# Layer-0 attention masks as a 0/1 multiply on VectorE in place of identity matmuls

### Which function is being tuned?

```python
def sdpa(q, k, v, mask):
    scores = einsum('bhqd,bhkd->bhqk', q, k) / np.sqrt(HD)
    scores = where(mask, scores, -1e30)
    return einsum('bhqk,bhkd->bhqd', softmax(scores), v)

def global_latent_attn(...):                 # 16 query heads, 4 kv heads
    causal = i[:, None] >= i[None, :]
    return merge_heads(sdpa(q, k, v, causal)) @ wo

def local_gqa_attn(...):
    diff = i[:, None] - i[None, :]
    mask = (diff >= 0) & (diff < 32)
    return merge_heads(sdpa(q, k, v, mask)) @ wo

x = hidden
x = x + global_latent_attn(rmsnorm(x, norm1_w), ...)
x = x + local_gqa_attn(rmsnorm(x, norm2_w), ...)
```

### What was edited?

The mask products are gone, and the scores are one matmul each. VectorE turns the two loaded masks into 0/1 tiles in float32 once, and then multiplies the exponentials in the ring by them in place: in the global stage the first 128 queries of each of a diagonal set's four heads (two multiplies of 128x256 per set), in the local stage the whole set (one multiply of 128x640). The value product of a masked set waits for the multiply instead of the exponential. In VectorE's program the copies and normalisations of the unit or tile before stand between these multiplies.

```diff
--- before.py
+++ after.py
@@ -136,6 +136,7 @@
 
     def __init__(self, sem, prefix):
         self.vst = sem(prefix + "_vst")
+        self.msk = sem(prefix + "_msk")
         self.score = sem(prefix + "_score")
         self.prob = sem(prefix + "_prob")
         self.pv = sem(prefix + "_pv")
@@ -202,8 +203,8 @@
         gates = sb("gates", [P, NT, E1])
         ident = sb("ident", [P, P])
         identb = sb("identb", [P, P], BF)
-        tri = sb("tri", [P, P], BF)
-        band = sb("band", [P, LW], BF)
+        tri = sb("tri", [P, P])
+        band = sb("band", [P, LW])
         cosT = sb("cosT", [P, 2, NT, HD])
         sinT = sb("sinT", [P, 2, NT, HD])
         normw = sb("normw", [P, 2])
@@ -265,7 +266,7 @@
 
         s_x0, s_x = sem("s_x0"), sem("s_x")
         s_first, s_const = sem("s_first"), sem("s_const")
-        s_identb = sem("s_identb")
+        s_identb, s_tri = sem("s_identb"), sem("s_tri")
         s_fold, s_foldc = sem("s_fold"), sem("s_foldc")
         s_vones = sem("s_vones")
         AG, AL, AB = AttSems(sem, "ag"), AttSems(sem, "al"), AttSems(sem, "ab")
@@ -589,16 +590,24 @@
                 for j in range(2):
                     h = 4 * kv + 2 * u + j
                     last = PE_.matmul(ps[:, 2 * u + j, 0:w], k0s[0:KS0, kv, bass.ts(kb, P)],
-                                      q0s[0:KS0, h, g * GT + q0:(g + 1) * GT], start=True, stop=not diag)
-                    if diag:
-                        last = PE_.matmul(ps[:, 2 * u + j, 0:P], identb[:, :], tri[:, :], start=False, stop=True)
+                                      q0s[0:KS0, h, g * GT + q0:(g + 1) * GT], start=True, stop=True)
                 last.then_inc(AG.score, 1)
 
-        def att0_pv(pe, n, par, bank, q0, first, last_set):
+        def att0_mask(dve, m, n, w):
+
+            for u in range(2):
+                dve.wait_ge(AG.prob, 2 * n + u + 1)
+                p = ring[:, 2 * (n % 2) + u, 0:2 * w].rearrange("p (h q) -> p h q", h=2)[:, :, 0:P]
+                V.tensor_tensor(p, p, tri[:, :].unsqueeze(1).broadcast_to([P, 2, P]), ALU.mult).then_inc(AG.msk, 1)
+
+        def att0_pv(pe, n, par, bank, q0, first, last_set, masked=None):
 
             w = GT - q0
             pe.wait_ge(AG.vst, n + 1)
-            pe.wait_ge(AG.prob, 2 * n + 2)
+            if masked is None:
+                pe.wait_ge(AG.prob, 2 * n + 2)
+            else:
+                pe.wait_ge(AG.msk, 2 * masked + 2)
             for h in range(4):
                 last = PE_.matmul(ps[32 * h:32 * h + 32, bank, q0:GT], vst[:, par, 0, :],
                                   ring[:, 2 * par + h // 2, (h % 2) * w:(h % 2) * w + w],
@@ -682,9 +691,7 @@
             for h in range(4):
                 last = PE_.matmul(ps[:, 2 * (kv % 2) + h // 2, (h % 2) * w:(h % 2) * w + w],
                                   k0s[0:KS0, kv, ds(P * t, P)], q0s[0:KS0, 4 * kv + h, ds(P * t, w)],
-                                  start=True, stop=False, skip_group_check=True)
-                last = PE_.matmul(ps[:, 2 * (kv % 2) + h // 2, (h % 2) * w:(h % 2) * w + w],
-                                  identb[:, :], band[:, 0:w], start=False, stop=True, skip_group_check=True)
+                                  start=True, stop=True, skip_group_check=True)
             last.then_inc(AL.score, 1)
 
         def loc_exp(act, t, kv, w, late):
@@ -696,9 +703,14 @@
             S_.activation(ring[:, kv, 0:4 * w].rearrange("p (b q) -> p b q", b=2), ps[:, b:b + 2, 0:2 * w],
                           ACT.Exp, scale=float(HD) ** -0.5).then_inc(AL.prob, 1)
 
+        def loc_mask(dve, t, kv, w):
+            dve.wait_ge(AL.prob, 4 * t + kv + 1)
+            p = ring[:, kv, 0:4 * w].rearrange("p (h q) -> p h q", h=4)
+            V.tensor_tensor(p, p, band[:, 0:w].unsqueeze(1).broadcast_to([P, 4, w]), ALU.mult).then_inc(AL.msk, 1)
+
         def loc_pv(pe, t, par, kv, w, tile0):
 
-            pe.wait_ge(AL.prob, 4 * t + kv + 1)
+            pe.wait_ge(AL.msk, 4 * t + kv + 1)
             if kv == 0:
                 pe.wait_ge(AL.vst, t + 1)
             for h in range(4):
@@ -1482,8 +1494,10 @@
                 dve_prep0(dve, *round_of(r), 1, routed_dve(dve, r))
 
             def tile(t, par, first, last):
-                if not first:
-                    loc_normalise(dve, t - 1)
+                for kv in range(HKV):
+                    loc_mask(dve, t, kv, P if last else LW)
+                    if kv == 2 and not first:
+                        loc_normalise(dve, t - 1)
             loc_loop(dve, tile)
             loc_normalise(dve, NT - 1)
             with dve.Fori(0, (E0 - NL) // 2) as i:
@@ -1604,8 +1618,6 @@
             def step(f, b):
                 if isinstance(b, int) and b == 0:
                     act.wait_ge(s_const, ALL_CONST)
-                    S_.activation(tri[:, :], tri_in, ACT.Copy)
-                    S_.activation(band[:, :], band_in, ACT.Copy)
                     act.wait_ge(s_fold, 2)
                     S_.activation(wl1[:, :], ps[:, 4, 0:3 * P], ACT.Copy).then_inc(s_foldc, 1)
                 act_prep0(act, f, b, 0, shared_act(act, b))
@@ -1677,7 +1689,7 @@
                         first_of_next()
                     if i == 0 and c >= 2:
                         pe.wait_ge(AG.oT, c - 1)
-                    att0_pv(pe, n0 + i, i % 2, bank, P * i, i == 0, False)
+                    att0_pv(pe, n0 + i, i % 2, bank, P * i, i == 0, False, TPG * c + i)
                     if i == 1 and c:
                         fin_transposes(pe, AG, c - 1, 6)
 
@@ -1704,14 +1716,19 @@
                 if isinstance(b, int) and b == 0:
                     dve.wait_ge(s_x, 16 * (NG - 1))
                     dve.wait_ge(s_const, ALL_CONST)
+                    V.tensor_scalar(tri[:, :], tri_in, MASKED / 2, None, ALU.is_gt).then_inc(s_tri, 1)
+                    V.tensor_scalar(band[:, :], band_in, MASKED / 2, None, ALU.is_gt).then_inc(s_tri, 1)
                 dve_prep0(dve, f, b, 0, shared_dve(dve, b))
             over_rounds(dve, step, 2)
             route_dve(dve, R0, False)
+            dve.wait_ge(s_tri, 2)
             for c, g, kv, n0 in plan0():
-                if c:
-                    dve_out(dve, AG, c - 1, 4 + (c - 1) % 2, n0)
-                if c:
-                    dve_normalise(dve, AG, c - 1, 6, (c - 1) // HKV, ((c - 1) % HKV) * 32, HD)
+                for i in range(TPG):
+                    att0_mask(dve, TPG * c + i, n0 + i, GT - P * i)
+                    if c and i == 0:
+                        dve_out(dve, AG, c - 1, 4 + (c - 1) % 2, n0)
+                    if c and i == 2:
+                        dve_normalise(dve, AG, c - 1, 6, (c - 1) // HKV, ((c - 1) % HKV) * 32, HD)
             dve_out(dve, AG, N_UNITS - 1, 4 + (N_UNITS - 1) % 2, N_SETS)
             dve_normalise(dve, AG, N_UNITS - 1, 6, NG - 1, 96, HD)
             dve_tail(dve)
```

### What does the profiler show before the change?

One profiled execution on the slowest core, in us unless ns is written; L12 is line 12 of the kernel. 1 busy time (PEld: TensorE's weight loads), 2 busy tenths in 40 slices (PEclk: granted clock), 3 DMA queues, 4 the chain that ended last, 5 costly groups with the idle time before them and its releaser, 6 DMA issues.

```text
span 1497.3 us, 26379 instructions
## 1 busy us (share of the span) xinstructions
PE 1328.0 (89%) x8806; PEld 656.3 (44%) x8806; DVE 637.6 (43%) x1366; ACT 855.5 (57%) x1052; POOL 84.2 (6%) x314
## 2 busy tenths in 40 slices
PE   5579999999988886999997559999989999999998
PEld 4453322222236665786765336665542222223221
DVE  4541000000013341011212556889867787788811
ACT  5667888888865552565332442222236666566697
POOL 0001000000000000003000000000000000000010
PEclk9889999999999999899998659999999999999999
DMA  3455000000001645000000493000000000000000
GB/s 104 71 69 69 20 1 1 1 1 1 1 0 26 84 65 80 16 0 2 15 14 17 84 136 51 10 17 18 9 1 1 1 1 1 1 1 1 1 15 14
DMA packets 35186, 38.13 MB, mean 25 GB/s; under 512 B 4225, under 2 KB 30497, under 8 KB 35105
## 3 DMA queue, kind: packets, MB, share of 16 engines
q1 hardware_dynamic: 35104, 37.04, 15.1%
HBM read 28.84 MB, written 8.13 MB: 25 GB/s over the span
## 4 chain that ended last, share of the span: by engine, by line
PE 71%; DVE 9%; ACT 9%; issue 7%; DMA 2%; SPq 1%; DVEq 0%; ACTq 0%
PE ps L795 9%; PE ps L1009 8%; PE ps L1077 8%; PE ps L603 7%; PE ps L591 7%; PE ps L1059 7%; PE ps L851 4%; PE ps L868 4%; ACT sb_ring L1620 4%; DVE sb_mxp L1018 4%; PE ps L824 3%; PE ps L952 3%; DVE sb_acc L812 2%; PE ps L683 2%; PE ps L705 2%
## 5 line engine op out<-in xcount | busy, mean ns | idle before, releaser
L1018 DVE TENSOR_REDUCE sb_mxp<-ps 128x512 f32 (+1 forms) x512 | 326.4, 685 | 81.3 <-PE ps L1009 80.4
L1068 ACT ACTIVATE sb_ring<-ps 128x1024 f32<-128x1024 f32 x256 | 249.4, 1021 | 117.8 <-PE ps L1059 117.0
L1620 ACT ACTIVATE sb_ring<-ps 128x1024 f32<-128x1024 f32 (+3 forms) x320 | 267.6, 894 | 54.3 <-PE ps L594 31.7
L1009 PE MATMUL ps<-sb_stack 96*128 (+1 forms) x512 | 185.5, 388 | 8.9 <-DVE sb_mxp L1018 4.8
L591 PE MATMUL ps<-sb_stack 72*128 72x512 bf16 (+3 forms) x640 | 168.7, 353 | 16.0 <-ACT sb_ring L1620 10.3
L1059 PE MATMUL ps<-sb_stack 98*128 98x512 bf16 x512 | 154.1, 387 | 13.7 <-DVE sb_mxp L1018 8.7
L812 DVE SCALAR_TENSOR_TENSOR sb_acc<-ps,sb_gates,sb_acc 128x128 f32<-128x128 f32 x288 | 81.0, 344 | 195.0 <-PE ps L795 105.0
L603 PE MATMUL ps<-sb_ring,sb_vst 128*32 128x512 f32 (+3 forms) x1280 | 150.8, 543 | 0.5 <-ACT sb_ring L1620 0.5
L795 PE MATMUL ps<-sb_wdn,sb_ring 128*128 128x128 f32 (+1 forms) x1152 | 144.2, 276 | 1.2 <-DVE sb_ring L973 1.2
L795 PEld LDWEIGHTS ps<-sb_wdn,sb_ring 128*128 128x128 f32 (+1 forms) x1152 | 139.1, 191 | 12.2 <-issue 5.7
L1077 PE MATMUL ps<-sb_ring,sb_vst 128*32 128x512 f32 x1024 | 140.0, 618 | 0.0
(11 more groups left out here) (165 smaller groups left out, 1283.6 us busy)
## 6 DMA issues: line engine op xcount, KB each, us to landing
sb_stack<-parts_dram SPq DMA_DIRECT2D x120, 128.0 KB, 6.5
parts_dram<-sb_pT SPq DMA_DIRECT2D x16, 384.0 KB, 2.6
sb_wup<-in_up SPq DMA_DIRECT2D x9, 256.0 KB, 4.8
sb_wdn<-in_dn SPq DMA_DIRECT2D x9, 256.0 KB, 5.8
sb_stack<-parts_dram SPq DMA_DIRECT2D x72, 32.0 KB
sb_wup<-in_up SPq DMA_DIRECT2D x10, 184.0 KB, 2.4
sb_wdn<-in_dn SPq DMA_DIRECT2D x10, 128.0 KB, 2.2
sb_x_all<-in_x SPq DMA_DIRECT2D x4, 256.0 KB, 3.2
```

Of the source, the lines that this page charges most:

```text
L1009: PE_.matmul(ps[:, bank, :], q1s[0:KS1, ds(hd + h0, 1), q0 + P * t:q0 + P * (t + 1)].rearrange("p o q -> p (o q)"), k1s[0:KS1, ds(hd + h0, ...
L1018: V.tensor_reduce(mxp[:, u % 2, ds(4 * hd + t, 1), kc:kc + 1], ps[:, max_bank(t, kc, spare)[0], :].unsqueeze(1), AX.X, ALU.max).then_inc(M ...
L1068: S_.activation(ring[:, 2 * par + w, :], ps[:, 2 * w:2 * w + 2, :].rearrange("p b n -> p (b n)"), ACT.Exp, scale=float(HD1) ** -0.5).then_ ...
L1620: S_.activation(ring[:, 2 * par + u, 0:2 * w].rearrange("p (h q) -> p h q", h=2), ps[:, 2 * u:2 * u + 2, 0:w], ACT.Exp, scale=float(HD) ** ...
```

### What were the times without the change?

| what | value |
|---|---|
| median of 3 runs | 1500.05 us (1493.87 to 1502.88) |
| span of the profiled execution | 1497.3 us |
| TensorE matmul busy | 1328.0 us (89%) |
| ScalarE busy | 855.5 us (57%) |
| VectorE busy | 637.6 us (43%) |
| causal products on line 594, first to last start | 104.3 to 401.2 us, 256 of them |
| band products on line 686, first to last start | 601.2 to 684.3 us, 256 of them |
| ScalarE idle that a causal product ended | 31.7 us |
| ScalarE idle that a band product ended | 30.2 us |

### Did it help?

| | before | after |
|---|---|---|
| median | 1501.47 us | 1527.32 us |
| span of the profiled execution | 1497.3 us | 1523.9 us |
| mean granted TensorE clock of that execution (1 is 2.4 GHz) | 0.948 | 0.911 |
| first score to the start of the last unit's copy, global stage | 104.3 to 428.8 us | 107.0 to 430.2 us |
| first score to the start of the last tile's copy, local stage | 601.2 to 685.7 us | 597.7 to 712.9 us |

What follows compares the result with a forecast made beforehand. TensorE was taken to pace local attention, ScalarE the off-diagonal global sets. The sum was 1500 - 3 (global) + 8 (local) = 1505 us, range 1491 to 1520 us.

Steps and rivals of the forecast that it cites:

- the local stage loses 8 us: Local attention: about 0.5 us more per tile of four, +8 us over 16 tiles, in place of the 18 saved.
- removing the products saves 18 us in the local stage: Local attention, 64 sets: four band products fewer per set take 0.28 us off TensorE, 18 us in all.
- the loop through the multiply closes over two sets, in about 2.5 us: Local attention: exponential 0.70, mask 0.81, value products 0.43, scores 0.28, handoffs 0.3; 2.5 us per two sets.
- the stage loses about 0.5 us per tile by this: Local attention, loop of odd sets: with transposes and ScalarE's copy of the finished tile, about 0.5 us more per tile.
- the global stage gains 3 us: Global attention, 64 diagonal sets: mask mostly eats what four products free; 0.05 us gained per set, 3 us in all.
- VectorE's load does not matter, only its latency: Local and global attention: VectorE has room in both, so its load matters only as latency; no separate size given.

### Why was the prediction wrong?

The prediction was 1505 us with a range of 1491 to 1520 us; the kernel took 1527.32 us, against 1501.47 before. The main cause is TensorE's clock. In the local stage it was granted at 1.2 GHz in all of 598 to 712 us, where the kernel before had 2.4 GHz from about 612 us on. The local stage went from 84.5 to 115.2 us (+30.7). With the removed TensorE work put back there as products that nobody reads (the idle products below), and everything else as changed, the clock returned to 2.4 GHz and the stage took 96.4 us: 18.8 of the 30.7 us went with the clock. The other 11.9 us are the multiply's place in the loop, with what the idle products themselves delay.

- **That the local stage loses 8 us, added up from durations read at a granted clock of 1.00: the step that failed.** The sum took 0.07 us for an identity product, and 0.43 and 0.28 us for a set's value products and scores, from a stretch at 2.4 GHz, and carried them over into a stage that has half of its score-side products gone. Before the change the stage begins at 1.2 GHz too (0.50 from 601 to 612 us) and then rises; that it would still rise was taken for granted. After the change it did not. TensorE's part of the loop, forecast at 0.71 us, took 1.51 us, and the stage lost 30.7 us. With neither products nor multiplies there, the low clock lasted for the first 32 us of the stage, and a tile (four sets) took 6.3 us at 1.2 GHz and 4.32 us at 2.4 GHz. The Trainium skill, in "TensorE: Matmul & The Clock Gate", section "What's actually happening", says that the throttled state is the default and that activity releases it; the trace agrees in that the clock rose again, to 1.00, once the idle products were added. Where TensorE issued scores two sets ahead of the value products instead of one, the two differ, and the measurement decides: its matmuls covered 49.4 of 52 us and the clock stayed at 0.50.
- **That removing the products saves 18 us in the local stage.** With no mask at all there, a tile at 2.4 GHz went from 5.06 to 4.32 us: 0.74 us, or 12 us over 16 tiles. The figure was half as large again as what it measured. ScalarE's idle time before an exponential, 0.47 us, was put down to the products, but it is a wait for the scores as well: with neither products nor multiplies it was still 0.18 to 0.61 us before most of them at 2.4 GHz.
- **That the loop through the multiply closes over two sets, in about 2.5 us.** Right in kind. The chain of waits shows exactly this loop: exponential 0.71, multiply 0.84, value products 0.76, scores 0.75, 3.24 us for two sets with the handoffs. With the clock back at 2.4 GHz it was 2.67 us; the scores took 0.45 us there and not 0.28, as the last of the four counts with its whole length. The multiply itself was forecast at 0.81 us and takes 0.82 to 0.83.
- **That the stage loses about 0.5 us per tile by this.** At 2.4 GHz, with the idle products, a tile took 5.92 us against 5.06 before: 0.86 us at most, as the idle products behind a tile's transposes also delay its value products. At 1.2 GHz it was 7.17 us. So of the 2.11 us per tile at most 0.86 are the loop's, and at least 1.25 the clock's.
- **That the global stage gains 3 us.** With the masks of the global stage alone moved to VectorE the kernel took 1497.61 us against 1499.01 before, no gain clear of the noise. The stage itself, from its first score to its last copy, took 324.5 us before and 323.2 in the changed kernel, and 319.4 to 323.2 in five further kernels with the same code there. That this lies near 3 us is luck, as both terms behind it were missed. A diagonal set gains 0.15 us (0.60 us per unit of four), not 0.05. And the first two units lose 8.4 us (18.0 to 26.4 us from the first score to the second unit's copy): the first multiply stands behind the router's work in VectorE's program, TensorE stood idle for 3.44 us before its first value product, and the clock was then 0.52 between 107 and 131 us, against 0.93 before. In four further kernels, which differ from the changed one in the local stage alone, TensorE waited just as long, but the clock was back at 1.00 by 117 to 121 us, and these units took 22.5 to 22.6 us. So some 3.8 of the 8.4 us hang on when the clock comes back; the other 4.5 were lost in these too.
- **That VectorE's load does not matter, only its latency.** One run bears this out: with scores two sets ahead and the clock restored by the idle products, VectorE's multiplies are off the chain altogether (a tile 5.46 us, all but 11% of the chain on TensorE).

The spans add up: 1.4 us later at the end of the global stage (2.7 us later at its start, 1.3 us shorter), 30.7 us in the local stage, 0.6 us less behind it, and 4.9 us less between the two stages (172.4 to 167.5 us), which the change does not touch; that stretch took 167.8 to 174.6 us in five further kernels, whose code there is the same. The sum is 26.6 us, the difference of the spans.

What stays open: which property of the removed products had brought the clock up. With scores two sets ahead, TensorE's matmuls covered 95 and 96% of the two long stretches of the local stage at 0.50; in the kernel before they covered 9.8 of the first 11 us (89%), and then the clock rose. So the share of time in which a matmul runs does not tell the two apart.

### What carries over to other kernels?

Before work is taken off TensorE, read the granted clock of the very stage, and how long it stays low at the stage's start: a stage that begins at 1.2 GHz can stay there once work is removed (here for all of the stage instead of its first 11 us), and then all of TensorE's durations in it change. A short product that fills a wait can be worth more than the time it takes; here 256 idle ones took 17 us off the changed kernel. And a new step on an engine that had no part in a loop gets its delay from that engine's program order as well: look at what stands ahead of its first use.

### What did the runs show of the hardware?

- The clock stayed low with TensorE busy. At 1.2 GHz its matmuls covered 101.2 of 114 us in the changed kernel's local stage, and 49.4 of 52 us with scores two sets ahead. The eight value products of a set took 0.65 us in the changed kernel and 0.43 us at 2.4 GHz, while the exponentials (0.70 us) and the multiplies (0.82 us) were the same at both levels.
- GpSimd's copies of the values slowed down beside the multiplies. The copy of 128x36 took 0.218 us before. After the change, where each of the local stage's 14 copies overlapped a multiply, the median was 0.482 us and the longest 0.771 us, and TensorE waited for it 12 times, 3.9 us in all:

```profile
L1259 POOL COPY sb_vst<-sb_v_all x16: 217/482/771, 545.9 to 699.7; 128x36 f32 x12, 128x36 f32<-128x36 f32 x4
...
  PEld ps L717: 3.9, 12
```

  The first line gives the shortest, the median and the longest in ns. Each of the 14 copies ended 0.076 to 0.079 us after the multiply that it overlapped. With scores two sets ahead, where the copies fell while VectorE stood idle, the longest was 0.218 us again. Not all of the wait is owed to the slow copies: with no mask at all, where the longest took 0.219 us, TensorE still waited 7 times, 2.0 us in all. The Trainium skill, in "GPSIMD Engine Reference", section "Specifications", says that GpSimd shares its SBUF interfaces with VectorE and that they contend when a VectorE instruction has two SBUF inputs; the multiply has two, and the trace agrees.
